# A graph network kernel without TensorE's twelve warm-up products

**Profiler page.** How to read it: one execution, slowest core, us unless ns; L and a number is a source line. 1 busy time by engine, 2 the same in 40 slices (tenths; PEclk the granted TensorE clock), 3 DMA queues, 4 the chain that set the end, 5 groups by cost and what they waited for, 6 DMA issues and landing times.

```text
span 82.6 us, 1201 instructions
## 1 busy us (share of the span) xinstructions
PE 79.1 (96%) x396; PEld 64.4 (78%) x396; DVE 68.0 (82%) x109; ACT 49.6 (60%) x98; POOL 14.7 (18%) x24
## 2 busy tenths in 40 slices
PE   6999999999999999999999999999999999999970
PEld 4577878887888888888888888888888888788960
DVE  2799999969995999999999256950799999999770
ACT  6199999888999699699900298900391330140500
POOL 6100570095037120000000030000000291000000
PEclk9999999999999999999999999999999999999999
DMA  0896199999999995189800670039000000000033
GB/s 14 257 275 240 23 344 305 344 421 393 390 389 415 397 369 157 39 338 321 327 6 0 222 286 0 0 98 383 27 0 8 0 0 0 0 0 0 0 127 127
DMA packets 6821, 14.54 MB, mean 176 GB/s; under 512 B 800, under 2 KB 1056, under 8 KB 6816
## 3 DMA queue, kind: packets, MB, share of 16 engines
q1 hardware_dynamic: 5152, 9.23, 34.0%
q0 software_dynamic: 1664, 5.24, 19.1%
HBM read 9.75 MB, written 0.52 MB: 124 GB/s over the span
## 4 chain that ended last, share of the span: by engine, by line
PE 89%; DVE 6%; DMA 2%; issue 0%
PE bank L719 26%; PE bank L776 18%; PE bank L857 13%; PE bank L827 11%; PE bank L669 7%; DVE onehot L427 5%; PE bank L730 5%; PE bank L845 3%; PE bank L791 2%; DMA ed_i<-edges 2%; PE bank L760 2%; PE bank L687 2%; DVE res L663 1%; PE bank L753 0%; DVE ed L417 0%
## 5 line engine op out<-in xcount | busy, mean ns | idle before, releaser
L456 DVE TENSOR_TENSOR w_lo<-raw,w_hi 128x1024 fp32r<-128x1024 f32 x14 | 16.5, 1218 | 0.0
L776 PE MATMUL bank<-wdst_r,src_r 128*128 128x512 f32 x64 | 15.4, 391 | 0.0
L312 ACT ACTIVATE wdst_r<-onehot,ew_hi 128x256 fp32r<-128x256 bf16 x32 | 14.0, 503 | 0.1
L776 PEld LDWEIGHTS bank<-wdst_r,src_r 128*128 128x128 f32 x64 | 11.9, 188 | 2.4
L719 PE MATMUL bank<-w_hi,t_hi 128*128 128x512 f32 x44 | 11.1, 393 | 0.0
L719 PE MATMUL bank<-w_hi,t_lo 128*128 128x512 f32 x44 | 11.0, 389 | 0.0
L304 ACT ACTIVATE w_hi<-raw 128x1024 fp32r<-128x1024 f32 x10 | 10.0, 1056 | 0.0
L827 PE MATMUL bank<-w_lo,t_hi 128*128 128x512 f32 x40 | 9.9, 389 | 0.0
L719 PEld LDWEIGHTS bank<-w_hi,t_hi 128*128 128x128 f32 x44 | 8.1, 188 | 2.1 <-issue 0.5
L427 DVE TENSOR_TENSOR onehot<-iota,ed 128x512 bf16<-128x512 bf16 (+1 forms) x14 | 9.6, 762 | 0.0
L719 PEld LDWEIGHTS bank<-w_hi,t_lo 128*128 128x128 f32 x44 | 8.2, 188 | 1.7
(11 more groups left out here) (111 smaller groups left out, 119.7 us busy)
## 6 DMA issues: line engine op xcount, KB each, us to landing
raw<-wt SPq DMA_DIRECT2D x6, 1024.0 KB, 5.9
src_r<-onehot POOLq DMA_DIRECT2D x6, 512.0 KB, 6.1
raw<-w SPq DMA_DIRECT2D x2, 512.0 KB, 5.2
src_r<-onehot POOLq DMA_DIRECT2D x1, 1024.0 KB, 12.0
w_hi<-wt POOLq DMA_DIRECT2D x1, 1024.0 KB, 15.9
x_sb<-x SPq DMA_DIRECT2D x2, 256.0 KB, 2.9
row_bias<-rows SPq DMA_DIRECT2D x1, 512.0 KB, 13.2
row_bias<-rows SPq DMA_DIRECT2D x1, 256.0 KB, 2.8
```

The source lines that it names most:

```text
L312: nc.scalar.activation(wdst_r[:, c, part], onehot[:, c // QUAD, 1, c % QUAD], ACT.Copy, scale=scale[:, c:c + 1]).then_inc(made, 1)
L456: nc.vector.tensor_tensor(w_lo[slot][:, part], raw[:, s % RAW, part], w_hi[slot][:, part].bitcast(F32), ALU.subtract).then_inc(wlo_made, 1)
L776: mm = nc.tensor.matmul(aw_ps[m][:], src_r[:, c % SRC_RING, m * P:(m + 1) * P], wdst_r[:, c].rearrange("p t n -> p (t n)"), start=c == 0, ...
```

**Timings so far.**

| what | before |
|---|---|
| median of 3 runs | 84.53 us (84.3 to 84.57) |
| the profiled execution: time, span | 84.39 us, 82.6 us |
| TensorE products (PE) busy | 79.1 us, 96% of the span |
| DVE busy | 68.0 us, 82% |
| ScalarE (ACT) busy | 49.6 us, 60% |
| chain that ended last, PE's share | 89% |
| the twelve products (PE) | start at 0.78 us, 2.72 us long |

**Computes.**

```python
edge_index = jnp.stack([src, dst])
h = jnp.maximum(_layernorm(x, axis=-1), 0.0)
x = x + _L0_gnn_ref(h, edge_index, L0_gnn_weight, L0_gnn_bias)
h = jnp.maximum(_layernorm(x, axis=-1), 0.0)
x = x + _L1_gnn_ref(h, edge_index, edge_weight, L1_gnn_ln_gamma, L1_gnn_ln_beta,
                    L1_gnn_cheb_W, L1_gnn_cheb_b, L1_gnn_lin_W, L1_gnn_lin_b)
```

**Modification.** The twelve products ahead of the first count, and the constant that numbers them, are taken out. TensorE's first instruction that does work is then the first count.

```diff
-WARM_MATMULS = 12
...
-            one_p, one_n = (nc.const_aps.tensor(1.0, (P, width), BF16) for width in (P, N))
-            for _ in range(WARM_MATMULS):
-                nc.tensor.matmul(aw_ps[0][:, 0:N], one_p, one_n, start=True, stop=True)
-
```

**Outcome.** The kernel now needs 0.67% more time.

| what | before | after |
|---|---|---|
| median of 21 runs | 84.43 us (84.3 to 84.87) | 85.13 us (84.51 to 85.91) |
| ratio, 95% interval | | 1.0067 (1.0051 to 1.0083) |
| the profiled execution: time, span | 84.39 us, 82.6 us | 84.70 us, 82.9 us |

The kernel became slower, by 0.70 us between the medians. The spread also grew, from 0.57 to 1.40 us. Each ratio here leaves out runs more than 1.5% above the shortest of their kernel, after the change the three longest (85.81, 85.86 and 85.91 us), whose lengths join on to the others without a gap, so that they may be the far end of the same spread and the ratio a little low.

What follows compares the result with a forecast made beforehand. It took DVE to set the pace before TensorE's chain from 6.84 us, which binds to the last store. A later clock rise shifts that chain about 0.75 us: 84.53 + 0.75 = 85.3 us, range 84.75 to 86.1.

Steps and rivals of the forecast that it cites:

- The twelve products delayed nothing: Kernel start: first count waits for DVE's chunk 0 at 3.36 us, so dropping the products frees no time on the path.
- They buy the clock: TensorE's start: products busy from 0.78 us bring the rise from 1.2 to 2.4 GHz near 5.3 us; without them later.
- A cost of the first product itself: Experiments' rival: first product's start, constants or code fetch cause the loss; one put back gives about 84.4 us; no chance given.
- The rise moves by as much as the first product: TensorE's clock: first product 2.6 us later, at 3.36 us, so the rise also 2.6 us later, near 7.9 us.
- a rise near 10.2 us with 1.8 us lost: Slower case: the clock's rise comes with a step of its own, up to 10.2 us, losing 1.8 us.
- a rise by 6 us with nothing lost: Strongest opposite case: counting keeps the rise at or before 6 us, DVE sets the pace to 6.84 us; 84.5 us or below.
- The price of the slow work: First turn 0.88 instead of 0.44 us, chunks 6 and 7 0.84 us; TensorE reaches chunk 8 at 7.4, not 6.84 us.
- the first six chunks as unharmed: Counts before the first turn: two cold products of about 0.21 us each just fit DVE's 0.43 us for a chunk.
- Nothing behind it absorbs the shift: After the eight products, ending near 8.6 instead of 7.89 us: no wait is long enough, about 0.75 us reaches the end.

**Why the prediction was right, and where it missed.**

**The twelve products delayed nothing.** It said that dropping them frees no time, since the first count waits for DVE's one-hot rows. Right: it started at 3.36 us with them and at 3.29 us without, in both cases 0.05 us after DVE had made the rows of the first chunk.

**They buy the clock, and this is the main cause of the loss.** It said that without them the change from 1.2 to 2.4 GHz comes later, into work that DVE no longer hides. Right. Products lasted 421 ns until about 5.5 us before and until about 6.8 us after, and 272 ns from there. These 1.3 us more at half rate are 0.64 us of work, of which 0.28 us fell into a wait for DVE that TensorE had before (ahead of the ninth chunk, at 6.84 us). In the profiled pair the first four transposes took 0.85 us at the slow rate, against 0.44 us for the same four at the full rate, the second turn of transposes began 0.32 us later, and the time was 0.31 us longer (84.70 against 84.39 us). With one of the twelve products put back the change came at 8.4 us in the profiled execution, which took 85.49 us: 1.6 us later and 0.79 us longer than with none. A cost of the first product itself is ruled out by the same kernel, as its median of four runs stayed at 85.31 us.

**The rise moves by as much as the first product, 2.6 us, from 5.3 to 7.9 us.** This step failed as a rule, though it came near the middle of what happened. The rise before was at 5.5 us, 4.7 us after the first product. The other executions show no fixed delay. From the first product of all to the rise it was 3.5 us with five put back just ahead of the first count, 5.4 us with six put back at the start, 3.5 and 3.2 us in two executions with none, and 7.6 us with one put back at the start. From the begin of the unbroken work it was 2.9 us with the six and 5.2 us with the one. The profile of the changed kernel has its rise 1.3 us later than before, not 2.6. The median loss of 0.70 us fits a typical rise near 7.7 us (an estimate: 6.8 us in the execution of 84.70 us, plus twice the 0.43 us by which the median lies above it), and the longest run, 85.91 us, a rise near 9.2 us by the same sum; for the execution of 85.49 us this sum gives the 8.4 us that its trace shows. The prediction's two other cases, a rise near 10.2 us with 1.8 us lost and a rise by 6 us with nothing lost, appeared in no profile. So what was one number is a spread, and it appears as one: 84.51 to 85.91 us in 21 runs after, against 84.3 to 84.87 us in the 21 runs before. The twelve products don't exclude long executions: of 19 later runs of the kernel before, three took 85.05 to 85.19 us.

The Trainium skill's page "TensorE: Matmul & The Clock Gate", section "What's actually happening", says that the activity monitor runs freely and isn't restarted by the kernel, so that the transition depends on where the first product happens to fall, and varies by about 500 ns each way. The runs agree that it varies from execution to execution of one program (6.5 and 6.8 us in two profiles). The size is larger here: the 1.40 us spread of the times stands for about 2.8 us of the rise (an estimate, at the half microsecond of time per microsecond of rise that the profiles show), and the measurement decides.

**The price of the slow work.** It put the first turn (the first four transposes) at 0.88 us; it took 0.85 us. It put one slow product at 0.21 us, which is right, and a full-rate one at 0.13 us; twelve of them took 1.31 to 1.32 us, 0.11 us each. It also took the first six chunks as unharmed, as two slow products would just fit DVE's 0.43 us for a chunk. That reading was wrong: the 0.43 us were a mean over eight single chunks and one group of four, and the single chunks start 0.34 us apart. At 0.43 us a chunk TensorE falls behind DVE from the first chunk on, and the first turn started at 5.83 us and not at 5.7, though the first count had begun 0.06 us earlier. These errors work in opposite directions. For a rise at 7.9 us the kernel with one product put back gives a shift near 0.8 us at the second turn (an estimate: 1.03 us later than before with a rise at 8.4 us, less half of the 0.5 us), where the prediction's terms gave 0.74 us.

**Nothing behind it absorbs the shift.** Right but for 0.08 us. Before, TensorE waited once more for DVE's rows, at 9.11 us for the seventeenth chunk, and in the profiled pair the shift of 0.32 us at the second turn was 0.23 us behind that place. Small differences further on brought it to 0.30 us at TensorE's last product.

The sum was +0.75 us from 84.53 us; measured were +0.70 us, 85.13 against 84.43 us. That the two lie so close is partly luck: the rule for the rise failed, and single executions after the change lay from 0.1 to 1.5 us above the median before.

What stays open: what decides the moment of the rise in a single execution. With six products at the start, ten runs fell into two clusters, 84.44 to 84.66 us and 85.32 to 85.88 us, with the same program and data; only one of the short ones was profiled. That the long runs of each kernel have late rises is argued from the six profiled executions, not read from their own traces. Whether the number of the products or their place counts for more is open as well.

**What to carry to other kernels.**

Products ahead of TensorE's first real work cost nothing as long as they end before its inputs are there, and can be worth about half of the time by which they bring the clock's rise forward, though only of the part of it that no other engine hides. A few may not do: one or six at the start left the median at 85.31 and 85.46 us, no better than none, and the twelve that filled the time until the first count gave 84.43 us. To see what they are worth, find in the trace where the products' duration steps down, and how long TensorE waits for another engine before it takes over the chain of waits. At half rate the rise can come later by twice that wait for nothing, here by 0.57 us for a wait of 0.28 us; what comes later than that is paid at half. A rise ahead of the take-over isn't free by itself: here TensorE took over at 6.84 us, and a rise at 6.8 us already cost 0.3 us. Judge such a change by many runs: one or two of 84.5 us would have shown this one as no change, and others as 1.7% slower.

**What the runs showed of the hardware.**

The moment of the clock's rise is not a property of the program. Two executions of one kernel had it near 6.5 and 6.8 us, and with six products at the start the times fell into two clusters more than 0.6 us apart.

The column of the granted clock doesn't show the slow start. The windows of the execution with one product put back, in 7.0 to 7.6 and 8.8 to 9.4 us (stretch, its length, PE busy (products), granted clock, DMA share, GB/s):

```profile
7.00:7.60 0.60, 0.60 (x4) 1.00 0.53 201
...
8.80:9.40 0.60, 0.60 (x8) 1.00 0.55 133
```

Both read 1.00 and fully busy, yet the first stretch holds four products and the second eight. The record of the granted clock in this trace begins at 8.38 us, with the rise, and the column reads 1.00 ahead of it as well. The records of three other traces begin with the rise too, at 5.47 us before the change, at 5.90 us with five products put back just ahead of the first count and at 6.13 us with six at the start; the two traces of the changed kernel hold no record at all. At a kernel's start the level has to be read from the mean duration of products of one shape, 421 against 272 ns here, or from their number in stretches of equal length.
